# Expert results gathered by token in four spans, with the second normalisation inside the span loop

**Profiler page.** How to read it: one execution, slowest core, us unless ns; L and a number is a source line. 1 busy time by engine, 2 the same in 40 slices (tenths; PEclk the granted TensorE clock), 3 DMA queues, 4 the chain that set the end, 5 groups by cost and what they waited for, 6 DMA issues and landing times. The chain is left out here.

```text
span 559.6 us, 19214 instructions
## 1 busy us (share of the span) xinstructions
PE 359.9 (64%) x8125; PEld 247.5 (44%) x8125; DVE 296.5 (53%) x1031; ACT 178.6 (32%) x310; POOL 182.9 (33%) x225
## 2 busy tenths in 40 slices
PE   5722076407959965887598597769997985016550
PEld 5721044203425444345344485458886864014430
DVE  6871123249646646733664376125788888415540
ACT  4522032202973232124222310225556553102210
POOL 5377347720103133103311231400000505724773
PEclk9997588755988976895689676689999997559765
DMA  8966313250013014003200420400000102231310
GB/s 248 302 226 232 106 52 108 70 167 2 0 42 81 1 49 117 1 1 85 80 1 2 100 63 17 101 5 2 19 29 19 58 20 76 82 101 33 93 41 12
DMA packets 40696, 39.80 MB, mean 71 GB/s; under 512 B 9156, under 2 KB 30176, under 8 KB 40640
## 3 DMA queue, kind: packets, MB, share of 16 engines
q1 hardware_dynamic: 36544, 31.44, 20.1%
q0 software_dynamic: 4096, 7.57, 4.1%
HBM read 20.42 MB, written 19.53 MB: 71 GB/s over the span
## 5 line engine op out<-in xcount | busy, mean ns | idle before, releaser
L493 POOL DMA_INDIRECT expert_rows<-X,KQ x64 | 62.4, 974 | 121.4 <-DVE KQ L1295 94.6
L692 PE MATMUL bank<-XNT,cw 128*128 (+1 forms) x192 | 91.6, 636 | 8.6 <-issue 7.9
L692 PEld LDWEIGHTS bank<-XNT,cw 128*128 128x128 f32 x192 | 38.5, 203 | 57.2 <-issue 56.1
L652 PE MATMUL bank<-ident,W 128*128 128x128 f32 x64 | 13.1, 339 | 66.0 <-DVE W L1346 66.0
L652 PEld LDWEIGHTS bank<-ident,W 128*128 128x128 f32 x64 | 8.8, 171 | 80.8 <-issue 44.7
L714 PE MATMUL bank<-KQ 32*32 32x64 f32 x1024 | 28.3, 294 | 18.8 <-DVE VKA L1469 16.2
L500 POOL DMA_INDIRECT out_x<-W x32 | 31.7, 992 | 24.9 <-DVE W L1363 15.8
L503 POOL DMA_INDIRECT token_rows<-W x32 | 30.7, 958 | 22.4 <-DVE W L1357 12.9
L714 PEld LDWEIGHTS bank<-KQ 32*32 32x32 f32 x1024 | 26.0, 159 | 21.1 <-issue 21.1
L1346 DVE TENSOR_SCALAR W<-W 128x128 f32<-128x128 f32 x64 | 18.0, 357 | 29.4 <-DMA W<-expert_rows 29.4
L833 PE MATMUL bank<-W 32*32 32x64 f32 x1024 | 28.0, 220 | 8.0 <-ACT W L1066 5.6
(11 more groups left out here) (213 smaller groups left out, 803.8 us busy)
## 6 DMA issues: line engine op xcount, KB each, us to landing
expert_rows<-XG SPq DMA_DIRECT2D x21, 264.0 KB, 4.1
W<-expert_rows SPq DMA_DIRECT2D x16, 264.0 KB, 2.8
W<-gate_rows SPq DMA_DIRECT2D x32, 128.0 KB, 3.0
MX<-gate_rows SPq DMA_DIRECT2D x64, 64.0 KB, 2.2
X<-in_L_attn_hidden_states SPq DMA_DIRECT2D x4, 512.0 KB, 6.5
token_rows<-W SPq DMA_DIRECT2D x8, 256.0 KB, 4.7
XG<-token_rows SPq DMA_DIRECT2D x8, 256.0 KB, 5.1
out_x<-X SPq DMA_DIRECT2D x16, 128.0 KB
```

The costliest lines, as they stand in the source:

```text
L493: g.indirect_dma_start(slots_d[k], bass.IndirectOffsetOnAxis(ap=sidx[:, Q * TQ + n:Q * TQ + n + 1], axis=0), X[:, t1, :], None).then_inc(s ...
L652: last = tr(ps[e % 2][:, P * c:P * c + P], (EO if k else XE)[e % 4][:, c, 0:D], ident[:, :])
L692: last = mm(ps[n % 4][:, :], cw[:, kind * KT + j, :], XNT[:, b, ds(s * 512 + j, 512)], start=j == 0, stop=j == KT - 1)
```

**Timings so far.**

| what | value |
|---|---|
| time, median of 3 (lowest to highest) | 565.77 us (559.93 to 566.44) |
| profiled execution: its time / its span | 561.33 us / 559.6 us |
| mean granted TensorE clock (share of full speed) | 0.797 |
| PE matmul busy | 359.9 us (64%) |
| DVE busy | 296.5 us (53%) |
| ACT busy | 178.6 us (32%) |
| POOL busy | 182.9 us (33%) |

**Task.**

```python
x = x + 0.5 * ffn(layernorm(x))
x = x + attn(layernorm(x))
x = x + 0.5 * ffn(layernorm(x))

def ffn(x):   # top-1 routing to 8 experts, capacity C = 512 rows each
    probs = softmax(x @ Wr + br); gate = max(probs); idx = argmax(probs)
    pos = cumsum(onehot(idx)) * onehot(idx); tokens with pos >= C give 0
    row = gate * x                       # into slot (idx, pos)
    eo = relu(row @ W1[idx] + b1[idx]) @ W2[idx] + b2[idx]
    return gate * eo                     # back to the token

def attn(x):  # 4 heads of 32, chunks of 32 tokens
    q, k, v = silu(causal_conv4(x @ W.T))
    beta, gamma, mix = sigmoid(x @ Wb.T), sigmoid(x @ Wdec.T), sigmoid(x @ Wmix.T + bias)
    o_d = delta_rule_chunkwise(l2norm(q), l2norm(k), v * beta)
    o = (1 - mix) * o_d + mix * ema(v, gamma)
    return rmsnorm(o) * w @ Wo.T
```

**Modification.** Each expert's results are stored as they are, by SyncE, to a table in expert order; a slot index per token (`gidx`, capped at the first of 128 zero rows) is kept from routing. After all stores GpSimd gathers the 32 tiles by token, span by span, into a buffer that shares space with the kept q. A row buffer of the first pass is free once TensorE has transposed it. Residual, statistics and normalisation work on one span (eight tiles); spans 0 and 1 are done ahead of the loop, span s + 2 in iteration s. Roots come from one reciprocal root per span with a Newton step, placed on ScalarE behind the joins. Gates are projected before q, k and v, and ScalarE's and VectorE's loops over spans are unrolled.

```diff
@@ SyncE, first pass
-                    if e >= 4:
-                        sp.wait_ge(s["returned"][e % 4], 16 * SL * (k * E // 4 + e // 4))
+                    if e >= 4 and k:
+                        sp.wait_ge(s["returned"][e % 4], 16 * SL)
+                    if e >= 4 and not k:
+                        sp.wait_ge(s["rows_used"], e - 3)
...
+                def store_results(e):
+
+                    sp.wait_ge(s["eout_ready"], e + 1)
+                    sp.dma_start(eout_d[CAP * e:CAP * e + CAP, :].rearrange("(p s) d -> p (s d)", s=SL),
+                                 EO[e % 4].rearrange("p s d -> p (s d)")).then_inc(s["stored"][e % 4], 16)
...
-                for grp in turns:
-                    g4 = slice(grp * TG, grp * TG + TG)
-                    sp.dma_start(XB[:, g4, :], back_v[:, g4, :]).then_inc(sem(f"read_{grp}"), 16)
...
                 for s in range(SG):
+                    spread_beta(s)
+                    spread_decay(s)
                     if s:
                         spread_left(s - 1)
-                    spread_gates(s)
+                    spread_mix(s)
@@ GpSimd
+                if k == 0:
+                    for r in range(4):
+                        pool.wait_ge(s["stored"][r], 16 * E // 4)
+                    pool.wait_ge(sem("rest_zeroed"), 16)
+                    for grp in turns:
+                        for t1 in range(grp * TG, grp * TG + TG):
+                            g.indirect_dma_start(QNT[:, place_of[1][t1], :], None, eout_d,
+                                                 bass.IndirectOffsetOnAxis(ap=gidx[:, t1:t1 + 1], axis=0)).then_inc(sem(f"gathered_{grp}"), 16)
+                    return
...
-                        g.indirect_dma_start(back_d, bass.IndirectOffsetOnAxis(ap=XE[e % 4][:, c, DI - 1:DI].bitcast(U32), axis=0),
-                                             EO[e % 4][:, c, :], None).then_inc(s["returned"][e % 4], 16)
@@ TensorE
-            for n in range(NG):
-                turn_group(s, n, n % 2)
-                if n == 1:
-                    pe.wait_ge(s["xnT_taken"], 2)
-                if 1 <= n < 7:
-                    project(0, True, [n - 1])
-            project(0, True, range(6, NP))
-            pe.wait_ge(s["xnT_taken"], NG)
+            turn_pair(0)
+            project(0)
             gram(0, True)
+            turn_pair(1)
             q_sums(0, True)
             with pe.Fori(0, SG - 1) as i:
-                project(i + 1, False, range(6))
+                project(i + 1)
                 join_first(i)
-                project(i + 1, False, range(6, NP))
                 join_second(i)
                 gram(i + 1, False)
+                turn_pair(i + 2)
                 q_sums(i + 1, False)
@@ ScalarE
-            with act.Fori(1, SG) as i:
-                take(i, False, range(6))
-                square_k(i)
-                take_join(i - 1)
-                take(i, False, range(6, NP))
-                root_k(i)
-                copy_gram(i, False)
-                roots(i, False)
+            for i in range(SG - 1):
+                take(i + 1)
+                take_join(i)
+                root_k(i + 1)
+                if i + 2 < SG:
+                    root_variance(i + 2)
+                copy_gram(i + 1, False)
+                if i + 2 < SG:
+                    take_turned(i + 2)
+                roots(i + 1, False)
@@ VectorE
+            def residual_stats(s):
+
+                for b in range(B):
+                    grp = b * NG // B + s
+                    dve.wait_ge(sem(f"gathered_{grp}"), 16 * TG)
+                    tiles = range(grp * TG, grp * TG + TG)
+                    for m in tiles:
+                        did(v.scalar_tensor_tensor(out=X[:, m, 0:D], in0=QNT[:, place_of[1][m], :], scalar=hgate[:, m:m + 1], in1=X[:, m, 0:D],
+                                                   op0=ALU.mult, op1=ALU.add))
+                    for j, m in enumerate(tiles):
+                        dve_steps.wait(3)
+                        did(v.bn_stats(st_group[:, j, :], X[:, m, 0:D]))
+                    for j in range(TG):
+                        dve_steps.wait(3)
+                        done = did(v.bn_aggr(mv_pair[s % 2][:, b * TG + j, :], st_group[:, j, :]))
...
-            chunk(0, True)
+            residual_stats(0)
+            normalise(0)
+            residual_stats(1)
+            take_beta(0)
+            chunk_k(0)
+            chunk_v(0)
             scales(0)
             norm(0)
-            with dve.Fori(0, SG - 1) as i:
-                dve_steps.enter(i, 0, 2 + 30 + 1 + 1 + 5 + 2)
+            normalise(1)
+            for i in range(SG - 1):
                 solve(i)
-                chunk(i + 1, False)
+                if i + 2 < SG:
+                    residual_stats(i + 2)
+                take_beta(i + 1)
+                chunk_k(i + 1)
                 average(i)
+                chunk_v(i + 1)
                 scales(i + 1)
+                norm(i + 1)
+                if i + 2 < SG:
+                    normalise(i + 2)
+                else:
+                    dve.sem_inc(sem("xn_ready_a"), 2 * TG)
                 join(i)
-                norm(i + 1)
```

More of the change, by code:

```diff
@@ L136, in macaron_kernel @@
         rstd = sb("rstd", [P, NT])
+        gidx = sb("gidx", [P, NT], U32)
         prod = sb("prod", [P, 2, 128])
@@ L202, in macaron_kernel @@
         lanes = lambda a, k: a.rearrange("p (l j) -> p l j", l=k + 1)
+        QNT = QN[:, :, :].rearrange("p m d -> p (m d)").rearrange("p (t d) -> p t d", d=D)
+        st_group = W[8][:, 1024:1024 + TG * 6].rearrange("p (t x) -> p t x", x=6)
+        mv_pair = [W[9][:, 1024 + 16 * r:1040 + 16 * r].rearrange("p (t x) -> p t x", x=2) for r in range(2)]
         st = W[9][:, 512:512 + NT * 6].rearrange("p (t x) -> p t x", x=6)
@@ L246, in ffn_sems @@
                 "hidden_ready", "eout_done", "eout_ready", "added")} | {
-                n: [sem(f"{n}_{r}") for r in range(4)] for n in ("w1_in", "rows_in", "returned")}
+                n: [sem(f"{n}_{r}") for r in range(4)] for n in ("w1_in", "rows_in", "returned", "stored")}
         XQ = 4
@@ L307, in _ @@
                 load_ffn(0)
-            for e in range(E):
-                sp.dma_start(back_v[:, SL * e:SL * e + SL, :], W[10][:, SL * DI:SL * DI + D].unsqueeze(1).to_broadcast([P, SL, D])).then_inc(sem("back_zeroed"), 16)
+            zero_row = W[10][:, SL * DI:SL * DI + D]
+            sp.dma_start(eout_d[N:N + P, :], zero_row).then_inc(sem("rest_zeroed"), 16)
             with nc.allow_non_contiguous_dma(reason="small"):
@@ L365, in ffn_io @@
                     load_rows(e)
+                def store_results(e):
[3 more added lines that the diff above has]
+                if k == 0:
+                    for e in range(4, E):
+                        load_w1(e)
+                        load_rows(e)
+                        store_results(e - 4)
+                    for e in range(E - 4, E):
+                        store_results(e)
+                    return
                 for e in range(4, E):
@@ L583, in turn_weights, with turn_pair @@
                         tr(ps[n % 4][:, 0:P], wsc[n] if n < 3 * KT else woraw, ident[:, :]).then_inc(w_turned, 1)
[L585 to L592, removed]
+            def turn_pair(s):
+                if not (isinstance(s, int) and s < 1):
+                    pe.wait_ge(sem("proj_taken"), s * NP)
+                for r in range(2):
+                    pe.wait_ge(sem("xn_ready_a"), s * 2 * TG + (r + 1) * TG)
+                    passed()
+                    for j in range(TG):
+                        last = tr(ps[r][:, P * j:P * j + P], XN[:, r, j, :], ident[:, :])
+                    last.then_inc(sem("xn_turned_a"), 1)
             def centre_router():
@@ L683, in passed, with project @@
                 pe.sem_inc(sem("pe_passed"), 1)
-            def project(s, first, part):
-                for n in part:
+            def project(s):
+                pe.wait_ge(sem("xnT_taken_a"), s * 2 + 2)
+                for n in range(NP):
                     kind, b = n // 2, n % 2
-                    if n >= 4 or not first:
+                    if n >= 4:
                         pe.wait_ge(sem("proj_taken"), NP * s + n - 3)
[L690 to L694, removed]
+                    if kind == 0:
                         passed()
@@ L697, in project @@
                                   start=True, stop=True)
+                    else:
+                        for j in range(KT):
+                            last = mm(ps[n % 4][:, :], cw[:, (kind - 1) * KT + j, :], XNT[:, b, ds(s * 512 + j, 512)],
+                                      start=j == 0, stop=j == KT - 1)
                     last.then_inc(sem("proj_done"), 1)
@@ L705, in gram @@
                     if m % 8 == 0:
-                        if first and m < 16:
-                            pe.wait_ge(sem("proj_taken"), NP * s + 4)
-                        else:
```

(136 more changed lines are left out.)

40 lines of the change are left out of this document (17 added, 23 removed).

**Effect.** Change in run time: -3.1%.

The changed kernel takes 543.72 us (median of 4 runs, 541.56 to 545.46) and the kernel before 566.11 us (median of 4, 559.93 to 570.64). The ratio is 0.9688, with a 95% interval of 0.9628 to 0.9748. In the profiled executions the span fell from 559.6 to 541.4 us, by 18.2 us.

The account below looks back on a forecast made before the run. The prediction took the kernel to be bound by hand-overs around the change. It added 7 us ahead of the loop and 8 us in it to 15 us, and forecast 550 us, range 538 to 562.

Parts of the forecast that it names:

- 7 us ahead of the loop: Ahead of the loop: first projection near 124 us instead of 131.45, saving 7 us.
- 8 us in it: In the loop: beta's wait hidden by projecting gates first, 2 to 3 us saved per pass, 8 over three.
- The eighth output: First expert pass: at 3.36 us per expert, ready near 98 us instead of 107.
- all rows were stored: End of first expert pass: the eighth expert's output stored near 102 us, an estimate.
- the second group could be summed: Ahead of the loop: 8 gathers, some 10 us, precede span 0, so its rows land near 114 us.
- the forecast 124: Ahead of the loop: first projection near 124 us instead of 131.45.
- 8 us of work: Before the first projection: sums, statistics, root and normalisation of 8 tiles take about 8 us.
- one whole set of projections follows either way: Ahead of the loop, after the first projection starts: a full set of projections follows with or without the change.
- The gates first were to save TensorE's wait for the masked products: In the loop: of the hidden beta wait, only the 4.06 us behind it is TensorE's loss.
- the 2.52 us of gates that no longer stand between the joins: In the loop: a cost, as the gates' 2.52 us no longer fill the wait between the joins.
- The feared loss: Slower case, chance 0.05: VectorE's 7 us per span delay masked products in both loop spans, gates delay projections; 578 us.
- VectorE's added work would go into its waits for projections: In the loop: VectorE's added 7 us per span goes into its waits for projections.

**Why the prediction was right in direction and range, and where its terms were off.**

The forecast was 550 us, 538 to 562, and faster; measured were 543.72 against 566.11 us. The main cause is the way back of the first pass's results. With the old scatter and read-back put back alone into the changed kernel, the first sum came at 120.56 instead of 106.66 us, the loop over spans began 10.2 us later, of 13.1 us that the whole change gained up to there, and the time rose from 543.72 to 551.87 us. Results are now stored in expert order without waiting for GpSimd, so the expert pass keeps its 3.36 us per expert, and the first span needs 8 of the 32 gathers instead of all 32 scatters. The gates first come close behind: with them alone put last again the loop began 7.45 us later and the time was 549.37 us. The two losses add up to more than the 13.1 us, so they are not shares of the gain: each part is worth more with the other in place.

The forecast added 7 us ahead of the loop to 8 us in it. Measured were 13.1 and 6.6, of which 18.2 us were left at the end of the span.

1. The gain ahead of the loop was put at 7 us and measured 13.1 (start of the second span's projections, 173.72 to 160.59). The mechanism was right, the term too small. The eighth output was forecast for about 98 us and ended at 97.38; all rows were stored at 100.3, not 102, and the second group could be summed at 112.45, not 114, so the first projection came at 120.11 instead of the forecast 124. Two of these 4 us were lost in the addition: rows in at 114 and 8 us of work make 122.

2. The step "one whole set of projections follows either way" failed. From the first projection to the first chunk products it took 28.3 us before and 24.3 after. Before, six groups of transposes stood between the projections, and the first eight matmuls of q ran right after a stretch with little TensorE work, in 6.76 us instead of 3.60, at a granted clock of 0.53. In the changed kernel the slow start falls on the short gates, 3.57 us instead of 1.90, at 0.50. This brought 4.0 us; 2.2 of them were given back, 1.4 because the second span's normalisation stands before the first masked products (one of its small VectorE instructions took 1.90 us beside a product of GpSimd, 0.17 for the other spans) and 0.9 by that span's transposes.

3. The loop was forecast at 8 us and brought 6.6, but not for the reason given, and that the two come near is luck. The gates first were to save TensorE's wait for the masked products, 4.06 us a pass, and to cost the 2.52 us of gates that no longer stand between the joins, and the added transposes, which measured about 1 us. These terms make some 0.5 us a pass, not the 2 to 3 that were counted. With the gates put last again in the changed kernel, that wait and VectorE's 9 us waits for beta came back, and the three passes took 148.3 instead of 147.4 us. What the chunk products no longer take (34.5 to 24.0 us over three passes), the two joins take instead (30.9 to 44.0 us). Of these 13.1 us, 7.9 are waits with no releaser in the profile and 2.6 a wait for ScalarE's copy of the first join, both of which the gates had filled. That is 4.4 us a pass where the forecast had 2.52. The waits without releaser come 126 to 128 small matmuls apart, so TensorE most likely runs out of instructions there.

4. The earlier gates are worth something, but ahead of the loop. With the gates last, the second span's projections began 7.45 us later: the first span has nothing else under which beta's way through HBM could hide, which cost 3.05 us, and the second span's scale-and-shift on VectorE then fell beside two products of GpSimd and took 5.77 instead of 2.13 us.

5. The loop's 6.6 us are mostly TensorE's jump back and what follows it, for which the forecast has no term. Before, TensorE idled 4.48 and 3.46 us at the two jumps, and the projections behind them took 22.4 and 23.5 us, at a granted clock of 0.84 and 0.74 in their first 10 to 11 us, a mean of its two levels, 2.4 GHz (1.00) and 1.2 GHz (0.50, as above). In the changed kernel the gaps are 1.93 and 1.11 us, the clock there 1.00, and the projections take 20.8 us each. Unrolling TensorE's loop alone in the kernel before removed the gaps and 7.3 us of the passes, and took the time to 552.8 us. Transposes ahead of the jump (gaps 3.36 and 3.71 us) and unrolled loops on the other two engines (4.13 and 4.54 us) did not. All kernels with the old TensorE loop show the long gap, all with the new one the short gap, so where the loop's head lies in the instruction stream is the likeliest reason; that was not tried by itself, and the cause stays open.

6. The feared loss, that statistics and normalisation would fall on VectorE's chain in the loop, did not come. That VectorE's added work would go into its waits for projections was right: over the three passes these fell from 28.1 to 8.6 us while its busy time rose from 82.7 to 100.4 us, and TensorE's wait for the masked products is about 1 us, 9.7 before. Only ahead of the loop did the normalisation delay the masked products, by the 1.4 us of point 2, and in one pass of the loop it cost the 1 us.

**What to carry to other kernels.**

Where results leave and come back through memory by single-engine indirect transfers, store them as they are and gather only what the next stage needs first: the work to do stays the same, but 8 transfers stand on the path instead of 32. Before moving a piece of work out of a wait, see what it hides: the gates between the joins covered waits that the profile shows only as "issue". Look at the first instructions behind a loop's jump back on the busiest engine, and try that engine unrolled before rearranging its body: one line took the kernel before to 552.8 us.

**What the runs showed of the hardware that was not expected.**

A jump back on TensorE cost 3.5 to 4.5 us of idle time in the kernel before and nothing when unrolled. The Trainium skill, "Runtime: NRT & Kernel Launch", section "Instruction fetch mechanics", says that prefetch is sequential and that a taken branch to a page outside the window forces a fetch of that page before execution goes on. The traces agree in this: the jump shows two stalls of 0.9 to 3.1 us before the first weight loads in the kernels with the old TensorE loop and one of 1.3 to 2.8 us in those with the new one, and the instruction queue moved fewer packets without it, 35 instead of the 40 of the other seven kernels. Which page a jump went to no run shows. From the pages of the profile, of the kernel before and of the kernel with TensorE unrolled, packets, MB and share:

```profile
q8 instruction: 40, 0.66, 0.5%
```

```profile
q8 instruction: 35, 0.57, 0.5%
```

VectorE's scale-and-shift of a span, 2.13 us for three of the four spans of the changed kernel, took 7.89 us for the fourth, beside which GpSimd ran three products:

```profile
242.63 7.89 DVE L1434 TENSOR_SCALAR XG<-X,W,rstd 128x128 f32<-128x128 f32 x8
...
250.44 0.68 DVE L1529 TENSOR_TENSOR W<-W,bank 128x512 f32<-128x512 f32 x1
```

```profile
242.90 2.35 POOL L562 TENSOR_TENSOR MX<-MX,W 128x1024 f32<-128x1024 f32 x1 [8.85 <-DMA MX<-gate_rows]
245.20 2.34 POOL L574 TENSOR_TENSOR W<-W 128x1024 f32<-128x1024 f32 x1
247.50 1.91 POOL L576 TENSOR_TENSOR VKA<-W,small 128x1024 f32<-128x1024 f32 x1
```

Three of VectorE's eight instructions took 2.44, 2.38 and 1.95 us, one beside each product, the other five 0.34 us each, four of them after the products ended at 249.41. The Trainium skill, "SBUF — State Buffer", section "SBUF: two separate sides", states that the two engines share a pair of ports which, when VectorE's instruction runs in a mode that uses two ports or reads two SBUF tensors, goes to whichever instruction starts first for its whole length while the other engine is blocked. The trace agrees with the waiting; in which mode VectorE ran no run here shows. The next masked products were delayed with it, but TensorE lost only 1.01 us there.
